# Expert stages of an eight-stage model: ten gathers ahead in places of their own, and no carrier operations

### Which function is being tuned?

```python
def _L1_ffn_ref(x, Wr, W1, b1, W2, b2):
    CAP_FACTOR = 1.5
    xf = x.reshape(-1, D)
    cap = int(CAP_FACTOR * T / E)
    logits = xf @ Wr.T
    vals, idx = jax.lax.top_k(logits.T, cap)
    w = jax.nn.softmax(vals, axis=-1)
    xg = xf[idx]
    h = jax.nn.gelu(jnp.einsum('ecd,esdm->ecsm', xg, W1) + b1[:, None], approximate=False)
    y = jnp.einsum('ecsm,esmk->ecsk', h, W2) + b2[:, None]
    y = y.reshape(E, cap, D) * w[..., None]
    out = jnp.zeros_like(xf).at[idx.reshape(-1)].add(y.reshape(-1, D))
    return out.reshape(orig_shape)
...
x = x + _L1_ffn_ref(_layernorm(x, axis=-1), L1_ffn_Wr, L1_ffn_W1, L1_ffn_b1, L1_ffn_W2, L1_ffn_b2)
x = x + _L1_attn_b_ref(_layernorm(x, axis=-1), ...)
x = x + _L1_ffn_ref(_layernorm(x, axis=-1), L1_ffn_Wr, L1_ffn_W1, L1_ffn_b1, L1_ffn_W2, L1_ffn_b2)
```

### Which lines change?

The gathers run ten ahead of the scatters in place of five. Each expert's rows have a place of their own in SBUF (48 in place of 6), so a gather waits no longer for a place. The landing of gathers is counted on twelve semaphores in turn. The carrier operations before gathers and before scatters are gone; the waits of a scatter for its result and for the scatter before are kept.

```diff
-    FETCH = 5
+    FETCH = 10
...
-            carrier = st.sb("carrier", [1, 2 * E])
-            xg = st.sb("xg", [P, NB, D])
+            xg = st.sb("xg", [P, E, D])
...
-            gathered = [st.sem(f"gathered{q}") for q in range(NB)]
+            gathered = [st.sem(f"gathered{q}") for q in range(FETCH + 2)]
...
                     def gather(e):
-                        if e >= NB:
-                            pool.wait_ge(g_turned, e - NB + 1)
-                        g.tensor_tensor(carrier[:, 2 * e:2 * e + 1], ident[0:1, 0:1], ident[0:1, 0:1], ALU.mult)
-                        g.indirect_dma_start(out=xg[:, e % NB], out_offset=None, in_=xn_dram[:, :],
+                        g.indirect_dma_start(out=xg[:, e], out_offset=None, in_=xn_dram[:, :],
                                              in_offset=bass.IndirectOffsetOnAxis(ap=tok[:, e:e + 1], axis=0))\
-                            .then_inc(gathered[e % NB], 16)
+                            .then_inc(gathered[e % (FETCH + 2)], 16)
 
                     def scatter(e):
                         pool.wait_ge(y_ready, e + 1)
                         if e:
                             pool.wait_ge(added, e * 16)
-                        g.tensor_tensor(carrier[:, 2 * e + 1:2 * e + 2], ident[0:1, 0:1], ident[0:1, 0:1], ALU.mult)
                         g.indirect_dma_start(out=dest[:, :], in_=y[:, e % 3], in_offset=None,
...
                     def turn(e):
-                        pe.wait_ge(gathered[e % NB], 16 * (e // NB + 1))
+                        pe.wait_ge(gathered[e % (FETCH + 2)], 16 * (e // (FETCH + 2) + 1))
                         if e > 1:
                             pe.wait_ge(g_copied, e - 1)
-                        nc.tensor.transpose(psX[:, e % 2, 0:P], xg[:, e % NB], ident[:]).then_inc(g_turned, 1)
+                        nc.tensor.transpose(psX[:, e % 2, 0:P], xg[:, e], ident[:]).then_inc(g_turned, 1)
```

### What does the profiler show before the change?

How to read it: one execution, slowest core, us unless ns; L and a number is a source line. 1 busy time by engine, 2 the same in 40 slices (tenths; PEclk the granted TensorE clock), 3 DMA queues, 4 the chain that set the end, 5 groups by cost and what they waited for, 6 DMA issues and landing times. The chain is left out here.

```text
span 3371.3 us, 50722 instructions
## 1 busy us (share of the span) xinstructions
PE 2332.2 (69%) x18150; PEld 1534.0 (46%) x18150; DVE 2016.3 (60%) x4546; ACT 1062.9 (32%) x1939; POOL 995.1 (30%) x1651
## 2 busy tenths in 40 slices
PE   4588888888888577999996768992065278740364
PEld 2344444444444354666663555771044145520243
DVE  4477777777777645666663454648822267649321
ACT  3111111111111233555553233751022146620222
POOL 1233334343343211111110021000066465400465
PEclk9799999999999687999997886986567579965666
DMA  2533433443443100000000000001055200010453
GB/s 65 127 72 79 89 81 69 89 87 69 82 88 62 40 10 1 2 2 2 2 2 8 14 7 2 4 4 50 20 113 108 63 3 4 4 51 0 94 103 68
DMA packets 229153, 155.03 MB, mean 46 GB/s; under 512 B 119450, under 2 KB 219058, under 8 KB 224818
## 3 DMA queue, kind: packets, MB, share of 16 engines
q1 hardware_dynamic: 203570, 135.06, 17.9%
q0 software_dynamic: 16896, 12.60, 2.8%
q10 hardware_dynamic: 8448, 4.20, 0.4%
HBM read 127.57 MB, written 23.21 MB: 45 GB/s over the span
## 5 line engine op out<-in xcount | busy, mean ns | idle before, releaser
L2282 POOL TENSOR_TENSOR cell1s_keep<-cell1s_S,cell1s_gate 128x256 f32<-128x256 f32 x512 | 315.3, 616 | 617.1 <-DVE cell1s_decay L2307 617.1
L2375 PE MATMUL cell1s_psP<-cell_dm,cell_lhs 104*128 104x256 f32 x1024 | 358.1, 431 | 200.1 <-DVE cell_dm L2315 193.2
L2354 ACT ACTIVATE cell1s_psU<-cell1s_psP 128x256 f32<-128x256 f32 x512 | 188.4, 368 | 836.6 <-PE cell1s_psP L2375 836.6
L2321 DVE TENSOR_TENSOR cell1s_wt<-cell1s_psU,cell1s_gate 128x256 f32<-128x256 f32 x512 | 217.6, 425 | 214.4 <-ACT cell1s_psU L2354 214.4
L2375 PEld LDWEIGHTS cell1s_psP<-cell_dm,cell_lhs 104*128 104x128 f32 x1024 | 152.9, 188 | 405.1 <-DVE cell_dm L2315 371.3
L2363 PE MATMUL cell1s_psR<-cell1s_S,cell1s_lhs 128*72 128x256 f32 x1028 | 308.5, 381 | 14.5 <-POOL cell1s_lhs L2275 13.2
L2370 PE MATMUL cell1s_psP<-cell1s_decay,ident 128*128 128x256 f32 x1024 | 305.5, 380 | 8.4 <-DVE cell1s_decay L2307 8.4
L798 DVE TENSOR_REDUCE cluster_nmax<-cluster_psQ 128x2 f32<-128x512 f32 x256 | 165.1, 687 | 160.2 <-PE cluster_psQ L989 159.3
L2307 DVE TENSOR_TENSOR cell1s_decay<-cell1s_S,cell1s_gate 128x256 f32<-128x256 f32 x512 | 217.7, 425 | 33.0 <-DMA cell1s_gate<-cell_gate 13.2
L2370 PEld LDWEIGHTS cell1s_psP<-cell1s_decay,ident 128*128 128x128 f32 x1024 | 188.9, 188 | 66.1 <-DVE cell1s_decay L2307 14.7
L2315 DVE TENSOR_TENSOR cell_dm<-cell1s_psR,cell1s_mask 40x256 f32<-40x256 f32 x514 | 208.3, 405 | 1.0 <-PE cell1s_psR L2363 0.9
(11 more groups left out here) (469 smaller groups left out, 4954.7 us busy)
## 6 DMA issues: line engine op xcount, KB each, us to landing
cell1s_gate<-cell_gate SPq DMA_DIRECT2D x128, 544.0 KB, 8.5
moe6e_w<-in_m_w SPq DMA_DIRECT2D x48, 256.0 KB, 2.7
moe8e_w<-in_m_w SPq DMA_DIRECT2D x48, 256.0 KB, 2.8
cell_lhs<-cell_kn SPq DMA_DIRECT2D x512, 8.0 KB
cell_dm<-cell_v SPq DMA_DIRECT2D x256, 8.0 KB
moe6e_w<-in_m_w SPq DMA_DIRECT2D x48, 64.0 KB, 2.8
moe8e_w<-in_m_w SPq DMA_DIRECT2D x48, 64.0 KB, 3.0
cell_v<-cell1p_raw SPq DMA_DIRECT2D x8, 256.0 KB, 2.5
```

Of the source, the lines that this page charges most:

```text
L2282: g.tensor_tensor(half(keep, h).rearrange("p q (n i) -> p q n i", n=BL), half(S, h).rearrange("p q (n i) -> p q n i", n=BL), om.unsqueeze( ...
L2321: v.tensor_tensor(half(wt, h).rearrange("p q (n i) -> p q n i", n=BL), psU[h][:, 0:256].rearrange("p (q n i) -> p q n i", q=2, n=BL), w.un ...
L2354: nc.scalar.activation(psU[h][:, 0:256], psP[h][:, 0:256], ACT.Tanh).then_inc(u_ready[h], 1)
L2375: nc.tensor.matmul(psP[h][:, 0:256], lhs2[0:DEEP, k % 2, s, h], dm[0:DEEP, k % 2, s, h], start=False, stop=True).then_inc(pre_ready[h], 1)
```

### What were the times without the change?

| | before |
|---|---|
| median of three runs | 3378.11 us (3372.27 to 3386.69) |
| profiled execution: its own time, its span | 3373.57 us, 3371.3 us |
| granted TensorE clock, mean of the span | 0.844 of full speed |
| busy: PE, DVE, ACT, POOL | 2332.2, 2016.3, 1062.9, 995.1 us |
| expert part of layer six | about 2437 to 2656 us |
| expert part of layer eight | about 3140 to 3366 us |
| scatter, issue to landing: least, median, most | 3.2, 3.4, 4.8 us |
| gather, issue to landing: least, median, most | 2.5, 2.6, 4.6 us |

### What happened to the run time?

The kernel needs nearly the same time, 0.41% less.

| | before | after |
|---|---|---|
| median (runs) | 3377.64 us (8) | 3362.82 us (8) |
| ratio | | 0.9959, 95% interval 0.9947 to 0.9972 |
| span of the profiled execution | 3371.3 us | 3361.2 us |
| busy POOL | 995.1 us | 967.7 us |

The change gains 13.8 us of 3377.64 by the ratio (9 to 18 us by its interval), about half of the 26 us that were forecast. In the profiled executions, one of each kernel, the gain is 10.1 us.

A forecast was written before the change was run, and what follows sets the result against it. The prediction took a loop of scatters, each waiting for the one before, to bound the expert stages. Carriers 17, the loop through a gather 7 and weighing waits 2 made about 26 us off 3378: 3352 us, range 3322 to 3370.

The forecast's parts named there:

- That a loop of scatters, each waiting for the one before, sets the pace: In the two expert stages no engine is full; scatters waiting on each other set the pace, 4.19 us a turn.
- The carrier's 0.18 us in each of 94 turns, 17 us: Removing each scatter's carrier, 0.18 us on the path, 47 times in each of two expert stages, saves 17 us.
- The second loop, scatter, gather, TensorE, weighing, scatter: A loop through a gather, 8.91 us for two experts, goes with ten gathers ahead: 3 to 4 us saved a stage.
- That five more gathers at the start cost nothing: Five more gathers ahead, about 1.2 us each, end near 3152 us, just as the first result was ready.
- 2 us from carriers that wait for VectorE's weighing: In the expert stages, a few scatters whose carrier waits for VectorE's weighing give back 2 us more.
- Late landings, left as they are: Some scatters in the expert stages land only after 4.3 to 4.8 us, which the change leaves.
- The path to 3320 us: If the issue time belongs to the carrier and falls to 0.16 us, 30 us more go; no separate chance given.
- The slower side: Gathers following a scatter at once share its queue, delaying each landing 0.4 us over 94 turns: 3390 us; slower 0.06.

### Why was the prediction right in direction and range, and twice too large?

**Main cause.** The kernel gained 13.8 us (ratio 0.9959, 0.9947 to 0.9972) by two halves, which the timed runs put at about equal size. With the ten gathers ahead alone, carriers kept, it took 3372.7 us against 3380.2 (ratio 0.9981, 0.9970 to 0.9992); with the carriers out alone, five gathers ahead, 3372.8 us (0.9982, 0.9972 to 0.9991). In the traces both act on one quantity, the gap from the landing of a scatter to the start of the next: summed over the 94 turns (47 in each of the layers six and eight) it fell from 83.6 to 72.7 us, to 76.3 with the lead alone and to 77.9 with the carriers out alone.

The forecast was a gain of 26 us, with 0.70 on more than 0.5% faster and 0.24 on a change within 0.5%. The measured 0.41% (0.28 to 0.53) is in the second, less likely class. That the time lies in the range is due to the range's width, since the largest term was over four times too large.

**That a loop of scatters, each waiting for the one before, sets the pace: right.** (Its pieces, 3.36, 0.18 and 0.51 us, leave out the 0.14 us from a landing to the carrier, without which they do not make the 4.19 us of a turn; the sum of the gain did not need it.) After the change the chain of waits in the expert parts is this loop and nothing else, 4.1 us a turn, of which 3.3 is the scatter in flight.

**The carrier's 0.18 us in each of 94 turns, 17 us: the step that failed.** The prediction took 0.18 us of carrier and 0.51 us of issue as two times in line, and left the second whole when the first went. With the carrier gone the issue is 0.71 us, and the time from landing to next scatter fell only from 0.81 and 0.83 us (layers six and eight) to 0.77 and 0.79: 0.04 us a turn, 3.7 us in both layers. (With the carriers out alone the gaps sank by 5.7 us, as 2.0 more came out of turns that waited for a gather; with ten ahead those turns are gone anyway.) With three carriers before each scatter it was 0.87 and 0.90 us and the issue after them 0.29 us. So a carrier runs almost wholly beside something that the start of an indirect DMA needs anyway after GpSimd's release, some 0.7 us, and adds 0.036 us to it. The trace of before had it already; these are rows of its chain of waits in layer eight, with a carrier that was released late:

```profile
3287.76 3.26 DMA out<-moe8e_y,moe_tok
3291.02 0.34 DVE moe8e_y L569
3291.43 0.18 POOL moe8e_carrier L526
3291.62 0.28 issue
3291.90 3.22 DMA out<-moe8e_y,moe_tok
```

In layer eight the carrier started 0.14 us after the landing in most turns, but 0.23 to 0.37 us after it in seven, and the issue behind it was 0.51 us or correspondingly less (0.28 to 0.42), so that the scatter started 0.83 us after the landing in all of them; only where the carrier came at 0.54 us or later did it set the start, 0.16 us after its end. That is nearly the later of two times, and not a sum. One turn fits neither, that of the stall named below: its carrier came at 0.14 us and 1.38 us of issue followed.

**The second loop, scatter, gather, TensorE, weighing, scatter, which more gathers ahead would take off the path, 3 to 4 us a layer: the mechanism right, the size partly luck.** No such turn is left, and with the carriers kept ten ahead took 7.3 us off the gaps of both layers, as forecast. But about 1.7 us of that is a stall of GpSimd's issue after the 37th scatter of each layer, which is no wait for a gather and which ten ahead also removed; why is open. Another 0.4 us is ten more turns without a gather in them. That leaves about 5 us for the loop itself. TensorE's wait for gathered rows in layer eight fell from 91.8 to 6.5 us, yet only the long gaps counted.

**That five more gathers at the start cost nothing: wrong by 1.4 us in both layers together.** They take 1.25 us each, and the first scatter stands right behind the tenth: 12.6 us after the first gather in layer eight, not 11.9, and 12.7, not 12.1, in layer six. With six ahead and no carriers it was 11.8 and 11.5. (With five ahead and no carriers it was 12.7 and 11.5, so a part of this is not the gathers' number.)

**2 us from carriers that wait for VectorE's weighing: nothing there.** In the seven turns of layer eight before where a weighing released the carrier 0.23 to 0.37 us after the landing, as in the rows above, the scatter started the usual 0.83 us after the landing. The weighing ended 0.14 to 0.28 us after it, within the time that the start takes anyway; the chain named it because it ended last.

**Late landings, left as they are: true in the sum, blind to the cause.** Landings of over 3.9 us were 14 before (5 in layer six, 9 in layer eight) and 10 after (8 and 2); their sum over all turns went from 328.3 to 327.2 us. So layer six (202.7 and 202.5 us from first to last scatter) shows no gain: 5.1 us of shorter gaps went into 4.9 us of later landings. Layer eight got both, 209.2 to 197.4 us: 5.8 of shorter gaps and 6.0 of earlier landings. In 10 of the 14 late turns before, and in 8 of the 10 after, a packet of 16,384 bytes ran on q8, a queue of kind "instruction"; of the other six, four are the first scatter of a layer. With 36 idle TensorE instructions put before layer six and nothing else of it changed, most of the late scatters there became others, with the packets. But with five packets of layer eight after, which began 2.7 to 3.2 us after the scatter's start, the landings came at 3.26 to 3.64 us, so the packet alone does not decide. And late landings can outweigh a term: in the one profiled execution with the lead alone the landings took 7.3 us more than before, all that the gaps had given.

**The path to 3320 us**, by which the issue time falls to 0.16 us once the carrier is out, did not come: the issue grew to 0.71. (Its own 94 x 0.35 us is 33, not 30.) **The slower side**, 3390 us, by which gathers that share a scatter's queue and follow it more closely delay each landing by 0.4 us, did not come either. The queue is shared (in layer eight after, q0 has 144 packets in a turn with a scatter alone and 176 in most turns with a scatter and a gather), but no run shows such a delay, and its condition did not arise: a gather starts 1.9 us after the scatter in both kernels, and a scatter with one behind it takes a median of 3.34 us to land, 3.36 before.

**What stays open.** The kernels' times outside the two expert parts, where no edit reached but the idle TensorE work, differ between profiled executions from 2932 to 2940 us, at mean granted clocks of 0.837 to 0.847. A term of 3 or 4 us is therefore read from the gaps in the traces and not from totals; the 3 us by which the timed gain exceeds the 10.6 us of the expert parts in the traces can't be told from this. There is one trace of each kernel, so how much the landings differ between executions of one kernel is not known.

### What carries over to other kernels?

Where a wait is followed by a short operation and then by a time of "issue" before a DMA, take the time from the release to the DMA's start as one, and compare a turn in which the short operation was released late: if the issue is shorter there, the two overlap, and the operation is worth far less than its duration (here 0.04 of 0.18 us). A wait of 92 us on an engine off the path was worth some 2.5 us a layer. A deeper lead has a price too: each gather in front of the first scatter took 1.25 us, and with ten the first scatter of layer eight started 12.6 us after the first gather in place of 11.9; but the forecast from this alone, that six ahead would be as good as ten, missed: six ahead started 2.0 us sooner and still took 3371.0 us, 5 us more than ten ahead by the ratios, with one stall left in each layer and later landings. A gain of a few microseconds in a loop of waiting DMAs should be read from the gaps of the trace, and the landings beside them, since moving code alone changed which transfers landed late.

### What did the runs show of the hardware?

- The start of an indirect DMA on GpSimd after the landing of the one it waits for took 0.77 to 0.79 us with nothing between, and each 0.18 us operation put between added 0.036 us (0.04 where there was one).
- Back to back, gathers came every 1.25 us (0.94 us busy, 0.30 us of issue), and every 1.33 us with a carrier between, of whose 0.18 us about half was thus hidden.
- A scatter of 128 rows of 512 bytes landed after 3.3 us. In layer six of the kernel after, and with TensorE's code moved, it landed after 4.5 to 5.2 us in all twelve turns in which a 16,384-byte packet of the instruction queue, 0.9 to 1.7 us long, began 2.2 to 3.1 us after its start. In layer six after that came to about 10 us (seven landings, 1.4 us late each). In layer eight after only one of six such turns was late (5.19 us); what decides is open.
